# A recommendation tower: the flat layer computed transposed, its norm split, weight preparation ahead of the stream, and some scaling on GpSimd

**Profile.** The page is one execution under the profiler, slowest core; times in us unless marked ns, Lnnn a source line. Parts: engine busy times, 40 slices in busy tenths (PEclk is TensorE's granted clock), DMA queues, the critical chain, the costliest instruction groups (busy, mean ns, idle before and its releaser), DMA issues.

```text
span 215.4 us, 3315 instructions
## 1 busy us (share of the span) xinstructions
PE 164.1 (76%) x1189; PEld 111.0 (52%) x1189; DVE 120.4 (56%) x325; ACT 78.8 (37%) x221; POOL 108.5 (50%) x139
## 2 busy tenths in 40 slices
PE   0383409399777898675799599789969999979985
PEld 0181305163544456444375477385649676448574
DVE  1406201996483554846766719478648788876410
ACT  2103000242463454423424233274233655463152
POOL 4777774573575646657736566645755000352000
PEclk9998555859979699969589959699987999999999
DMA  6211991010111000231101012200101021000000
GB/s 198 94 29 26 277 346 26 12 30 12 24 22 28 21 13 22 58 75 30 24 15 24 20 27 67 67 24 21 25 20 27 18 53 29 0 2 3 0 0 0
DMA packets 9729, 9.76 MB, mean 45 GB/s; under 512 B 3665, under 2 KB 7377, under 8 KB 9458
## 3 DMA queue, kind: packets, MB, share of 16 engines
q1 hardware_dynamic: 5954, 5.18, 7.9%
q0 software_dynamic: 3328, 3.41, 7.1%
q10 hardware_dynamic: 432, 0.97, 1.3%
HBM read 7.98 MB, written 0.00 MB: 37 GB/s over the span
## 4 chain that ended last, share of the span: by engine, by line
PE 40%; DVE 22%; another core or an unknown queue 16%; issue 9%; ACT 7%; DMA 3%; POOL 2%; ACTq 0%; DVEq 0%; POOLq 0%
PE pz L487 7%; PE pf L503 5%; DVE y_ms L1091 4%; PE pc L451 4%; PE tu L434 4%; PE pf L529 3%; PE py L472 3%; PE pf L522 3%; DVE T L1100 2%; ACT gram L783 2%; DVE u_sum L1074 2%; PE tu L424 2%; DVE prod L1071 2%; PE py L503 2%
## 5 line engine op out<-in xcount | busy, mean ns | idle before, releaser
L389 POOL DMA_INDIRECT emb<-tables_dram,rows_at x104 | 100.5, 966 | 60.2 <-issue 26.2
L487 PE MATMUL pz<-T 128*64 128x67 f32 x512 | 24.4, 242 | 12.1 <-ACT gram L783 5.3
L451 PE MATMUL pc<-wbd,emb 128*128 128x192 f32 (+4 forms) x128 | 30.4, 348 | 2.9 <-issue 2.6
L451 PEld LDWEIGHTS pc<-wbd,emb 128*128 128x128 f32 x128 | 21.0, 208 | 21.9 <-issue 18.9
L487 PEld LDWEIGHTS pz<-T 128*64 128x64 f32 x512 | 19.9, 148 | 20.8 <-issue 14.9
L1091 DVE TENSOR_REDUCE y_ms<-ysq 128x16 f32<-128x512 f32 x32 | 20.4, 678 | 13.3 <-ACT ysq L772 9.9
L757 ACT ACTIVATE embT<-tu 128x256 f32<-128x256 f32 x26 | 9.9, 380 | 42.3 <-PE tu L424 26.2
L434 PE MATMUL tu<-mbd,embT 128*128 128x128 f32 x104 | 19.5, 316 | 4.8 <-ACT embT L757 4.4
L783 ACT ACTIVATE gram<-pz 128x268 f32<-128x268 f32 x32 | 12.5, 390 | 25.9 <-remote 15.2
L472 PE MATMUL py<-cs,wg 64*128 64x512 f32 x64 | 21.2, 749 | 0.0
L772 ACT ACTIVATE ysq<-py 128x512 f32<-128x512 f32 x32 | 17.3, 594 | 10.1 <-PE py L472 6.2
(11 more groups left out here) (142 smaller groups left out, 208.9 us busy)
## 6 DMA issues: line engine op xcount, KB each, us to landing
emb<-tables_dram,rows_at POOLq DMA_INDIRECT x104, 2.4
z<-gram SPq DMA_DIRECT2D x48, 32.0 KB
w<-w_dram SPq DMA_DIRECT2D x1, 1280.0 KB
wl<-wl_dram SPq DMA_DIRECT2D x1, 1024.0 KB
denseT<-denseT_dram ACTq DMA_DIRECT2D x1, 512.0 KB
w<-w_dram SPq DMA_DIRECT2D x1, 512.0 KB
comb_w<-comb_w_dram ACTq DMA_DIRECT2D x1, 311.0 KB, 3.1
sel<-sel_dram SPq DMA_DIRECT2D x1, 240.0 KB
```

The lines of the kernel that those rows point to most:

```text
L389: pool.indirect_dma_start(emb[:, 2 * pair + half, :], None, t["tables"], bass.IndirectOffsetOnAxis(ap=rows_at[:, 2 * g + half, j:j + 1], a ...
L451: mm = pe.matmul(PC[m % NPC][:, :, :].rearrange("p b c -> p (b c)")[:, col:col + n], of, wbd[:, :, :].rearrange("p b c -> p (b c)")[:, at: ...
L487: mm = pe.matmul(PZ[2 * PR * h:2 * PR * h + 2 * PR, ITEMS * b:ITEMS * (b + 1)], of[:, 0:2 * PR], of, start=True, stop=True)
```

**Starting point.**

- median of 3 runs: 217.25 us (217.03 to 221.46)
- the profiled execution: its own time, its span: 217.25 us, 215.4 us
- TensorE matmul / weight load, busy: 164.1 us (76%) / 111.0 us (52%)
- VectorE / ScalarE / GpSimd, busy: 120.4 / 78.8 / 108.5 us
- TensorE busy of 10 us from 20, 30, 40, 50, 110, 140 and 170 us: 2.42, 5.69, 7.81, 8.40, 9.76, 9.17, 9.66 us
- granted TensorE clock from 20, 30, 40, 50 us: 0.52, 0.62, 0.66, 1.00
- DMA rate in slices of 5.4 us from 0 us on: 198, 94, 29, 26, 277, 346, 26 GB/s
- an undisturbed gather: 0.94 us, the next one 1.25 us after it

**Task.**

```python
def _L0_rec_ref(dense_t, sparse_t, Wd, gd, bd, Ws, gs, bs, Wsi, gsi, bsi, Wl, gl, bl, dims_in_use):
    NI = 33
    TRIL_I, TRIL_J = np.tril_indices(NI, k=-1)
    x = layer_norm(dense_t @ Wd.T, gd, bd)
    y = layer_norm(jnp.einsum('bnd,ed->bne', sparse_t, Ws), gs, bs)
    y = jnp.einsum('bne,pn->bep', y, Wsi)
    y = layer_norm(y, gsi, bsi)
    y = jnp.swapaxes(y, 1, 2)
    T = jnp.concatenate([x[:, None, :], y], axis=1)
    Z = jnp.einsum('bnd,bmd->bnm', T, T)
    Zflat = Z[:, TRIL_I, TRIL_J]
    out = layer_norm(Zflat @ Wl.T, gl, bl)          # 528 -> 512
    mask = (jnp.arange(512) < dims_in_use)          # 384 are kept
    return out * mask
...
e = jnp.stack([tbl_0[ids[:, 0]], ..., tbl_25[ids[:, 25]]], axis=1)   # 512 x 26 x 64
z = _L0_rec_ref(r_dense_t, e, ...)                                   # r_dense_t is 512 x 256
h = jnp.concatenate([z, r_dense_t], axis=1)
h = jnp.maximum(h @ W_top1 + b_top1, 0.0)           # 512 columns
h = jnp.maximum(h @ W_top2 + b_top2, 0.0)           # 256 columns
y = h @ W_top3
```

**Modification.** The flat layer's product is turned: weights and merged products change places, so outputs stand on the partitions, in four chunks of 128, and the samples run along the columns. Its weights have their mean over the outputs taken off beforehand, so only the variance is left; it is summed by a product with ones over the squares. The division by the root is put off to the last product: the dense part and the second bias are multiplied by the root instead, and the result is divided by it once per sample. Scale and offset of the norm are folded into the first layer's weights and bias. All weights are issued at the start, with one semaphore for each use; folding and the dense layer (now for all four groups) stand ahead of the stream. GpSimd scales the rows of the last two quads and the dense part of the last two groups. The table of ticks becomes an explicit order for each engine. Eight groups of four matmuls on ones are added at the start (`warm_up`). The core of the diff:

```diff
+POOL_QUADS = QUADS - 2
+POOL_DENSE = NG - 2
+CHUNKS = [3, 0, 1, 2]
+KEPT_CHUNKS = KEPT // P
...
+            sp.dma_start(small_w[:, :], t["small_w"]).then_inc(l_small, 16)
             sp.dma_start(bias9[:, 0:E], t["bs"].partition_broadcast(P)).then_inc(l_nine, 16)
-            sp.dma_start(sel9[:, :, :], t["sel9"]).then_inc(l_nine, 16)
-            sp.wait_ge(gathered[5], 32)
-            for dst, src in ((wl, "wl"), (wlx, "wlx"), (gb, "gb"), (sel, "sel"), (gbsi, "gbsi"), (mask, "mask"),
-                             (glbl, "glbl"), (w1, "w1"), (b1, "b1"), (w2, "w2"), (b2, "b2"), (w3, "w3")):
-                sp.dma_start(dst[tuple(slice(None) for _ in dst.shape)], t[src]).then_inc(l_late, 16)
+            sp.dma_start(wlx_gbsi[:, :], t["wlx_gbsi"]).then_inc(l_small, 16)
+            sp.dma_start(wl[:, :, :], t["wl"]).then_inc(l_wl, 16)
+            sp.dma_start(w1[:, KEPT // P:, :], t["w1_dense"]).then_inc(l_dense1, 16)
+            sp.dma_start(w1[:, 0:KEPT // P, :], t["w1_flat"]).then_inc(l_flat, 16)
+            sp.dma_start(mask[:, :], t["mask"]).then_inc(l_late, 16)
+            sp.dma_start(b2_row[:, :], t["b2"].rearrange("(one m) -> one m", one=1)).then_inc(l_late, 16)
+            sp.dma_start(w2[:, :, :], t["w2"]).then_inc(l_late, 16)
...
+            def scale_rows(i):                                  # GpSimd
+                pool.wait_ge(u_r_ready, i + 1)
+                rows = emb[:, 4 * i:4 * i + 4, :]
+                pool.tensor_tensor(rows, rows, u_r[:, i % 2, :].unsqueeze(2).to_broadcast([P, 4, D]),
+                                   ALU.mult).then_inc(pool_scaled, 1)
+            def dense_scaled(g):                                # GpSimd; on VectorE for the first two groups
+                pool.wait_ge(d1_ready, H1 // P)
+                pool.wait_ge(f_sd_ready, g + 1)
+                wait_if_any(pool, h1_sum_ready, g)
+                pool.tensor_tensor(dense_sd[:, :, :], dense1[:, :, GROUP * g:GROUP * (g + 1)],
+                                   f_sd[:, :].unsqueeze(1).to_broadcast([P, H1 // P, GROUP]), ALU.mult).then_inc(dense_sd_pool_ready, 1)
...
-                    pe.matmul(f_bank(g)[:, :], zm[g % 2][:, k, :, :].rearrange("p a b -> p (a b)"), wl[:, k, :],
+            def flat_layer(g, n):                               # TensorE
+                c = CHUNKS[n]
+                out = f_chunk(g, n)
...
+                for k in range(KC):
+                    pe.matmul(out, wl[:, k, P * c:P * c + P], zm[g % 2][:, k, :, :].rearrange("p a b -> p (a b)"),
                               start=(k == 0), stop=False)
...
+            def variances(g):
+                if g < NG - 1:
+                    pe.wait_ge(sq_sum_ready, g + 1)
+                    pe.wait_ge(zT_ready, g + 1)
+                    pe.matmul(variance_bank(g), ones[:, :], sq_sum[:, :], start=True, stop=True).then_inc(var_done, 1)
+            def variance_part(n):                               # the last group: chunk by chunk
+                pe.wait_ge(zsq_ready, NG + n)
+                mm = pe.matmul(variance_bank(NG - 1), ones[:, :], sq[:, CHUNKS[n], :], start=(n == 0), stop=(n == 3))
+                if n == 3:
+                    mm.then_inc(var_done, 1)
...
-            def z_transposes(g):
-                pe.wait_ge(znorm_ready, g + 1)
-                for c in range(KEPT // P):
-                    mm = pe.transpose(f_bank(g)[:, P * c:P * c + P], znorm[:, P * c:P * c + P], ident)
-                mm.then_inc(tz_done, 1)
...
+            def second_bias(g):
...
+                for m in range(H2 // P):
+                    pe.matmul(layer2(g, m), b2_row[0:1, P * m:P * m + P], f_sd[0:1, :], start=(m == 0 or g == NG - 1), stop=False, skip_group_check=True)
+            def first_bias():
+                pe.wait_ge(l_flat, 16)
+                pe.wait_ge(l_small, 32)
+                for m in range(H1 // P):
+                    for c in range(KEPT_CHUNKS):
+                        mm = pe.matmul(PC[1][:, 0, m:m + 1], w1[:, c, P * m:P * m + P], glbl[:, 1, c:c + 1],
+                                       start=(c == 0), stop=(c == KEPT_CHUNKS - 1))
+                mm.then_inc(bl_done, 1)
             def dense_layer(m):
                 if m == 0:
-                    pe.wait_ge(l_late, 16 * 12)
-                    pe.wait_ge(wl5_ready, 1)
+                    pe.wait_ge(l_dense1, 16)
+                    pe.wait_ge(l_dense, 16)
...
+                    mm = pe.matmul(dense_bank(m)[:, :], w1[:, 3 + c, P * m:P * m + P], denseT[:, c, :],
...
+            def mlp1_last(c):
+                pe.wait_ge(zT_last_ready, c + 1)
+                for m in range(H1 // P):
+                    mm = pe.matmul(layer1(NG - 1, m), w1[:, c, P * m:P * m + P], zT[:, c, :], start=(c == 0), stop=(c == KEPT_CHUNKS - 1))
+                    if c == KEPT_CHUNKS - 1:
+                        mm.then_inc(m1_done, 1)
...
+            def warm_up(k):
+                if k == 0:
+                    pe.wait_ge(consts_ready, 2)
+                for _ in range(4):
+                    pe.matmul(PF[:, 0:P], ones[:, :], ones[:, :], start=True, stop=True)
...
-            for tick in range(START, END):
...
+            warm_up(0)
+            warm_up(1)
+            warm_up(2)
+            warm_up(3)
+            warm_up(4)
+            warm_up(5)
+            spread_matrix()
+            warm_up(6)
+            warm_up(7)
+            folded_weights()
+            first_bias()
+            dense_layer(0)
+            bias_sums()
+            transposes(0)
+            transposes(1)
+            dense_layer(1)
+            dense_layer(2)
+            dense_layer(3)
+            spread_products(0)
+            spread_products(1)
+            x_projected()
+            transposes(2)
+            transposes(3)
+            combine(0)
+            combine(1)
+            combine(2)
+            combine(3)
+            spread_products(2)
+            spread_products(3)
+            project(0)
...
+            flat_layer(3, 0)
+            flat_layer(3, 1)
+            variance_part(0)
+            flat_layer(3, 2)
+            variance_part(1)
+            flat_layer(3, 3)
+            variance_part(2)
+            mlp1_last(0)
+            variance_part(3)
+            mlp1_last(1)
+            mlp1_last(2)
+            second_bias(3)
+            mlp2(3)
+            mlp3(3)
...
+            def z_squares(g):                                   # ScalarE; z_copy(g) copies the kept chunks
+                act.wait_ge(f_done, 4 * g + 4)
+                act.activation(sq[:, :, :], PF[:, :].rearrange("p (c b) -> p c b", b=GROUP), ACT.Square,
+                               scale=float(OUT) ** -0.5).then_inc(zsq_ready, 1)
...
+            def square_sums(g):                                 # VectorE
+                dve.wait_ge(zsq_ready, g + 1)
+                dve.tensor_reduce(sq_sum[:, :], sq[:, :, :].rearrange("p c b -> p b c"), AX_X, ALU.add).then_inc(sq_sum_ready, 1)
...
+            def y_scaled(g):
+                dve.wait_ge(m3_done, g + 1)
+                dve.wait_ge(f_r_ready, g + 1)
+                dve.tensor_tensor(y_row[0:1, GROUP * g:GROUP * (g + 1)], layer3(g), f_r[:, :], ALU.mult).then_inc(y_ready, 1)
```

More of the change, by code:

```diff
@@ new lines, in _ @@
+            spread_products(2)
+            spread_products(3)
+            project(0)
+            transposes(4)
+            x_transposes()
+            combine(4)
+            spread_products(4)
+            combine(5)
+            x_sums()
+            transposes(5)
+            gram_products(0, 0)
+            spread_products(5)
+            combine(6)
+            gram_products(0, 1)
+            combine(7)
+            combine(8)
+            combine(9)
+            project(1)
+            combine(10)
@@ new lines, in _ @@
+            combine(11)
+            transposes(6)
+            spread_products(6)
+            transposes(7)
+            project(2)
+            spread_products(7)
+            combine(12)
+            combine(13)
+            gram_products(1, 0)
+            transposes(8)
+            gram_products(1, 1)
+            spread_products(8)
+            gram_products(2, 0)
+            project(3)
+            gram_products(2, 1)
+            combine(14)
+            combine(15)
+            combine(16)
@@ new lines, in _ @@
+            combine(17)
+            transposes(9)
+            spread_products(9)
+            gram_products(3, 0)
+            project(4)
+            gram_products(3, 1)
+            transposes(10)
+            combine(18)
+            combine(19)
+            spread_products(10)
+            transposes(11)
+            project(5)
+            spread_products(11)
+            combine(20)
+            combine(21)
+            gram_products(4, 0)
+            transposes(12)
+            gram_products(4, 1)
@@ new lines, in _ @@
+            spread_products(12)
+            gram_products(5, 0)
+            combine(22)
+            combine(23)
+            gram_products(5, 1)
```

(244 more changed lines are left out.)

856 lines of the change are left out of this document (418 added, 438 removed).

**Forecast.** The kernel was taken as bound by loads at the start, then by TensorE. From 217.25 us, 10 (start), 7 (stream) and 2 (end) were subtracted: 198 us, between 188 and 209 us; faster by over 2% at 0.91.

**Effect.** The edit cost 11.1% of the run time.

The changed kernel takes 244.56 us (median of 12 runs, 241.12 to 247.29); the kernel before, in 12 runs beside it, 220.33 us. The ratio is 1.1105, 95% interval 1.1019 to 1.1191: slower by 11%, where 198 us were forecast. The ratio is of each kernel's runs within 1.5% of its fastest (here six of twelve each, with medians of 218.57 and 242.55 us); the times in this text are medians of all runs.

A forecast was written before the change was run, and what follows sets the result against it.

The forecast's parts named there:

- The start: Up to the first block's summed squares: all weights issued at once bring these from 47.03 to about 37 us, 10 us gained.
- The stream: Between first and last block: TensorE sheds 12 us of work, 7 counted as gained; gathers need 130 us and leave room.
- The end: After the stream: transposed form takes normalising, transposing and scaling out of line, less GpSimd's scaling and other costs; 2 us gained.
- The strongest way to the other side: Front no earlier, gathers sharing queues with weights; GpSimd's scaling holds end 2 us: about 219 us; no chance of its own.

**Why the prediction was wrong.**

**The main cause.** The change made the kernel slower by 11% (244.56 against 220.33 us) because TensorE stands idle 22 us longer in the stream (the stretch from the first to the last block's normalisation), 42.9 us instead of 20.8 us, while its busy time there grows by 3.9 us only. While indirect gathers follow one another on GpSimd, the signals of TensorE's finished products come up to 8.4 us late in the changed kernel, mostly in a bunch 0.9 to 2.7 us after the last gather of the run. The kernel before releases its gathers mostly four at a time; the new order stands pairs of transposes side by side, which releases eight or twelve in a row, and places products behind copies that wait for those very signals: TensorE's idle time that ends with ScalarE's copies, before the two groups of products that wait for them most, grew from 7.6 to 18.2 us. Of TensorE's idle time, 13.3 us stood beside a late signal before and 31.8 us after. The two tests on the runs of gathers alone bear this out: with a pause after every four gathers the changed kernel took 235.19 us, 9.4 us less; the kernel before with eight gathers released at a time, and nothing else changed, took 254.11 us, 32 us more. The busy time hides two opposite parts: about 13 us of products left the stream and about 7 us came in, but the products that both kernels run took some 10 us longer, at a mean granted clock of 0.82 of full speed instead of 0.89.

**A second part is not due to the gathers.** With every indirect gather replaced by a plain load of as many consecutive rows no TensorE signal was late, and the changed kernel still took 187.25 us against 170.98 us for the kernel before: 16.3 us more; the profiled spans differ by 18.3 us, 8.6 us up to the first block, 6.9 us in the stream and 2.8 us at the end. With gathers the medians differ by 24.2 us and the profiled spans by 28.6 us, and the loss sits elsewhere: 0.4 us gained at the start, 26.1 us lost in the stream, 2.9 us at the end. So 19 of the 26 us of the stream are there only with indirect gathers, and the loss at the start only without them; of the total, 8 us by the medians and 10 us by the spans.

The steps of the prediction in order; by size the second missed most, a forecast gain of 7 us against a loss of 26.1 us:

1. *The start: "while the late weights move the chain stands still for 13.49 us", so issuing them early brings the first block 10 us forward.* This is the step that failed first. The row showed no wait for weights. It was VectorE waiting for TensorE's bias sums, which end at 24.09 us and whose semaphore rises at 36.82 us, 12.73 us late, with gathers following one another until 35.41 us. With plain loads in this kernel the same weights are issued behind the same twelve loads, and no signal is late. From the timeline of the kernel before:

```profile
23.46 0.63 PE L571 MATMUL pz<-comb_w,ones 26*128 26x32 f32 x2
...
33.22 0.94 POOL L389 DMA_INDIRECT emb<-tables_dram,rows_at  x1 [0.30 <-issue]
34.47 0.94 POOL L389 DMA_INDIRECT emb<-tables_dram,rows_at  x1 [0.30 <-issue]
...
36.95 0.19 DVE L990 COPY bias<-pz 128x32 f32<-128x32 f32 x1 [13.62 <-remote]
```

   The reckoning of the new start itself held as far as it went: the weights were used at 16.84 us, forecast about 17; the first block's squares were to be summed at 37 us, and with plain loads, whose rows come sooner, they were, at 37.2 us. With gathers it was 42.45 us, and the block was normalised at 48.9 us against 49.3 us before. In the old form the start could gain more: with plain loads the kernel before sums the first squares at 28.9 us, 8.3 us ahead of the changed one; TensorE is busy for 19.45 us ahead of its first block where the changed kernel, with the folding and the whole dense layer in front, is for 37.48 us. That this order causes the 8.3 us was not tested by itself; some of them may come from the plain loads being issued faster, which also brings the weights of the kernel before forward.

2. *The stream: TensorE loses 12 us of work, of which 7 are gained; the gathers need 130 us and leave room.* This step had two terms wrong. The work did leave the stream, about 13 us by its rows, but the flat layer in four chunks was put at no cost, and its products there took 19.6 us in place of 15.0 us; with the second bias and the variance products about 7 us came in. And the gathers were priced by their own length, while what they cost is TensorE's signals, and with them idle time and clock. Even with plain loads TensorE is busy in the stream for 106.2 us before and 107.5 us after: 10.0 us of products left, 6.3 us came in, and the products that both kernels run took 4.9 us longer at a granted clock of 0.94 instead of 1.00. With no hold at all on the gathers they ended at 135.7 us, and the kernel took 308.17 us, because TensorE was busy for only 21.53 of the 116 us from 20 us on. With every row there, the same stream then ran in 119.1 us instead of 169.0 us. Moving five transposes earlier in the order, meant to free the gathers, left the time at 244.49 us.

3. *The end: 2 us gained by the transposed form, net of what GpSimd's scaling gives back.* It lost 2.9 us. With VectorE doing the scaling that the change gave to GpSimd, the kernel took 240.62 us and the end 22.4 us, 0.8 us less than before. So the transposed form gains 0.8 us, and GpSimd's scaling costs 3.7 us. Most of that the prediction did not count at all: each engine closes the program with a DRAIN, and GpSimd's lasts 9.88 to 9.94 us in every run. Because GpSimd now does the last group's scaling, its DRAIN starts at 233.87 us and ends at 243.74 us, 3.05 us after the store is done and SyncE has reached its own; in the kernel before it was over at 205.27 us. The rest, some 0.7 us, is the scaling itself, which waits behind sixteen copies of GpSimd's own (214.18 to 219.39 us) and takes 1.26 us where VectorE takes 0.65 us. The Trainium skill, in "GPSIMD Engine Reference", section 4.1 "Engine selection", puts GpSimd at about half VectorE's speed for two inputs; these two durations agree.

4. *The strongest way to the other side: gathers share the queues with the weights, 219 us.* The gathers were named, but for the wrong reason: the late signals go on to the last gather at 188.5 us, long after the weights are in at about 17 us.

What the profile could have told beforehand: the consumer's idle time that ends at "remote" or "unknown queue" although its producer's row ended long ago. The Trainium skill, "Perfetto Trace Analysis", section "Tensor Engine Instruction (MATMUL, LD_WEIGHTS)", says that a matmul's end is estimated from its size, and that the semaphore is pushed only when PSUM has acknowledged the writes. In these traces half of the recorded signals come within 0.05 us of that end, so the row serves well where no gathers run, and not beside them.

Left open: what in the chip holds the signals back while gathers run, and whether the products themselves end later than their modelled rows, which the trace cannot tell apart; what it is about the gathers, since plain loads move as many packets and bytes through the same software queue and hold none, but also read consecutive rows and keep GpSimd busy for 0.54 instead of 0.96 us each; how much of the cost is the runs' length and how much the order that waits on the signals, since breaking the runs gave back 9.4 us of the loss and not all of it; and why TensorE idles in the stream for 12.9 us instead of 7.3 us without the gathers, most of the 6.9 us lost there. Part of the changed kernel's loss may thus lie in its order; it was not tested with the old order in place of the new.

**What to carry to other kernels.**

Before a wait in the chain is put down to loads, look up which semaphore it stands on and when the producer's row ended; a gap of several us between the two is a cost of its own, and here 13 us of products moved off the producer's stream did not buy it back. Where indirect gathers run beside TensorE, release them a few at a time and keep a pause between the runs: a limit on gathering ahead that protects no buffer was worth 64 us here (244.56 us with it, 308.17 us without). An order that looks denser on one engine must be checked for what it releases on the others. And before the last piece of work goes to another engine, look at how long that engine's closing DRAIN takes: here GpSimd's cost 3.05 us.

**What the hardware showed that was not expected.**

- TensorE's signals came late only beside indirect gathers: up to 12.7 us in the kernel before, 14.9 us with eight gathers at a time in it, 8.4 us in the changed one, never over 0.6 us with plain loads through the same queue. VectorE's, ScalarE's and GpSimd's did not.
- In one row of 104 gathers the late signals that the trace recorded came singly, often 11.2 us apart (75.77, 86.97, 98.17, 109.37, 120.57 us), which is nine gathers at about 1.25 us. After the last gather's end at 135.7 us it took until 151.4 us before the rest came.
- The number and the sum of late signals did not set the cost (137 us in sum in the faster kernel, 128 us in the slower). What differed is how much of TensorE's idle time stood beside them, 13.3 against 31.8 us.
- GpSimd's DRAIN at the end of the program took 9.88 to 9.94 us in all nine runs, beginning with GpSimd's last work; SyncE's took 0.01 us. Where GpSimd's last work came late, the program ended 3.05 us after everything else was done.
